# Attention projection stored without x and evacuated by ScalarE, residual added in the feed-forward stage

## The chip, the cores and the metric

The kernel runs on all 8 cores of one Trainium2 chip, one batch row (4096 positions of 1024 channels) on each core, with no exchange between cores. The metric is the device time of the slowest core in microseconds (us). A measurement of this kernel can tell about 2% from no change.

## What is computed

One adaLN layer. Cut to what matters here:

```
h = layernorm(x) * (1 + ca) + sa
z = causal_conv4(h @ in_proj_w)           # value part, gate part, 32 score columns
y = weighted cumulative sums of poly(z_v) * cos / sin(z_v * theta), divided by their
    cumulative weight, per-head rms norm, times W_re / W_im
x = x + ga * ((y * silu(z_gate)) @ out_proj_w)
h = layernorm(x) * (1 + cb) + sb
x = x + gb * ffn(h)      # two linear layers, weights ternary, activations 8 bit, gelu between
```

The first `x +` is the sum that the change moves. The scale `ga` is folded into the projection's weights.

## The kernel before

It has three stages after a setup. **Stage A** (attention) goes over 8 tiles `t` of 512 positions, and in each over 8 chunks `oc` of 128 channels. A software pipeline is written out by hand: one loop over steps `g` = 8t + oc, on every engine the same, and in a step each engine does its part for several chunks at different depth. Engines run their lists in order and meet only at semaphores. **The weight stage** reads w1 and w2, quantizes them and keeps them on the chip. **Stage B** (feed-forward) goes over 32 row tiles of 128 rows.

A step of stage A, engine by engine:

- VectorE (`a_vector`): `av_r` (L655, opens a step), the convolution `av_conv` (L663), `av_scan` (L685, L691, the scan L697, L701), in oc 0 to 3 `av_xn` (L616, normalises 128 rows of the next tile's x), `av_poly` (L673, then L676, which reads what TensorE spread into psRp), `av_yg` (L709). In oc 5 and 6 the next tile's weights (`av_pw`, `av_den`), in oc 0 `av_sarg` (L717).
- ScalarE (`a_scalar`): `aa_sincos` (L821, L824), `aa_gate` (L813), `aa_phi` (L834, L840), `aa_z` (copies of psZv and psZg, L800, L801, L807), in oc 7, 0, 1 and 2 the statistics `aa_stat` (L777, L780), and the squares `aa_sq` (L850, L853).
- TensorE (`a_tensor`): `ap_w` (L957, L960 into psYa, L967 into psQ, which waits for the squares), `ap_gc` (L935, gate convolution), `ap_rp` (L945, head weights spread into psRp), `ap_z` (L918), `ap_zg` (L927).
- GpSimd (`a_gpsimd`): the halo copies (L545, L548), the scan's carry (L554, L557) and the layer norm's arithmetic `ag_ln` (L564 to L583).

The **tail** of a tile stands in the steps of the next one. `ap_sr` (L980) spreads the per-head norm factors into psX and `av_u` (L724) multiplies the gates by them: eight head products, four in oc 1 and four in oc 2. Then `ap_o` (L990) multiplies by the projection weights, 8 matmuls for each of 8 blocks `q` of 128 rows by 512 columns, and `av_res` (L730) adds psX to the block of x that lies in `xr[q]`: four blocks in oc 3, four in oc 4. psX has two buffers, so each `ap_sr` or `ap_o` waits until VectorE has read the block two before it. SP requests the eight blocks of x in oc 1 (`a_xload`) and stores them to the DRAM tensor `xmid` in oc 3 and 4 (`a_store`).

In stage B, `b_load` fetches row tile u of `xmid` into one of four buffers `xs`. VectorE does `bv_out(i-2)` (L1406), `bv_stats(i+1)` (L1332), four `bv_gin` (L1369) with `bv_max` between them, `bv_ln` (L1343, L1347), `bv_q1` and `bv_back`. SP issues the transposes `b_t1` (q1f) and `b_t2` (q2f), the store and the next load. TensorE does `bp_w1` (L1477, 64 matmuls) and `bp_w2` (L1492, 64) in turn. GpSimd computes the layer norm's factor between `bv_stats` and L1347 and adds b2 (L1219).

The row tiles' pipeline on SP before the change:

```
for i in range(NU + 1):
    if i + 1 < NU: b_t1(e, i + 1)
    if i < NU:     b_t2(e, i)
    if i:          b_store(e, i - 1)
    if i and i - 1 + NXS < NU: b_load(e, i - 1 + NXS)
```

## Time and profile before

| | |
|---|---|
| median of 3 runs | 2603.17 us (2602.86 to 2746.03) |
| the profiled execution | 2601.53 us |
| its span on the slowest core (core 2) | 2600.0 us |
| spans of the eight cores | 2592.3 to 2600.0 us |
| busy share of the span | TensorE 79%, VectorE 75%, ScalarE 53%, GpSimd 31% |
| stage A | about 229 to 1473 us |
| weight stage | about 1473 to 1691 us |
| stage B | about 1691 to 2600 us |

Times in the profile count from the span's start on core 2. The span is 1.5 us below the execution's own time. "Idle before" is the time an engine stood still just ahead of an instruction, and what follows the arrow is what ended that idle time.

### The profile page before, as it was taken

The numbers are of one execution on the slowest core, as the hardware profiler recorded it, in microseconds if no ns is written. First come the engines' busy times: TensorE is split into PE (matmuls) and PEld (weight loads), VectorE is DVE, ScalarE is ACT, GpSimd is POOL, SyncE is SP. The second block draws the span as 40 slices with busy tenths as digits, with TensorE's granted clock in tenths as the row PEclk, the third lists the DMA queues.
The fourth block names the chain that finished last, engine by engine and source line by source line (L and its number), as shares of the span: only waits on it lengthen the run. The fifth ranks groups of instructions, "written<-read, shape, count | busy, mean of one in ns | idle before, by whom it ended". The sixth has DMA issues, their size and how long they took to land.

```text
span 2600.0 us, 30707 instructions; the slowest of 8 cores (2592.3 to 2600.0 us)
## 1 busy us (share of the span) xinstructions
PE 2058.8 (79%) x8370; PEld 883.4 (34%) x8370; DVE 1953.7 (75%) x2060; ACT 1389.7 (53%) x1550; POOL 804.1 (31%) x1538
## 2 busy tenths in 40 slices
PE   5827778878788887978897500279999999999998
PEld 0202333434333343433333200034444444444443
DVE  0236888898989989898999249877777777777773
ACT  0026787787878778687785144534333333333331
POOL 0014425152342514225000000144444444444441
PEclk9768888989898998989998655679999999999999
DMA  9731203122040322203012377123343333333432
GB/s 243 252 100 30 57 13 84 59 68 76 22 101 29 83 65 66 78 22 86 33 45 70 107 229 241 53 51 80 82 102 75 86 96 78 87 92 77 97 74 61
DMA packets 254889, 224.46 MB, mean 86 GB/s; under 512 B 206408, under 2 KB 206537, under 8 KB 250494
## 3 DMA queue, kind: packets, MB, share of 16 engines
q1 hardware_dynamic: 251662, 211.08, 30.4%
q0 software_dynamic: 3056, 11.40, 2.0%
q8 instruction: 69, 1.13, 0.2%
q14 instruction: 102, 0.84, 0.1%
HBM read 144.12 MB, written 33.57 MB: 68 GB/s over the span
## 4 chain that ended last, share of the span: by engine, by line
PE 58%; DVE 16%; DVEq 7%; DMA 6%; issue 5%; ACT 4%; ACTq 2%; SPq 1%; POOLq 1%; POOL 0%
PE psO L1492 17%; PE psH L1477 17%; PE psZg L935 5%; DVE So L697 5%; PE psX L990 4%; PE psQ L967 4%; DVE SC L685 2%; DMA wst<-w1T 2%; PE psX L980 2%; PE psZv L918 2%; DVE cv L663 2%; PE psZg L927 2%; DVEq L667 2%; DVEq L1148 2%; DMA wmh<-wmod 1%
## 5 line engine op out<-in xcount | busy, mean ns | idle before, releaser
L1477 PE MATMUL psH<-w1q,q1f 128*128 128x512 bf16 x2048 | 454.9, 383 | 61.8 <-ACTq L1453 33.9
L1492 PE MATMUL psO<-w2q,q2f 128*128 128x512 bf16 x2048 | 448.7, 380 | 7.0 <-DMA q2f<-q2h 7.0
L1451 ACT ACTIVATE h_act<-psH 128x1024 bf16<-128x1024 f32 x128 | 131.0, 1023 | 535.7 <-DVEq L1373 530.9
L1477 PEld LDWEIGHTS psH<-w1q,q1f 128*128 128x128 bf16 x2048 | 201.7, 99 | 309.8 <-issue 72.9
L697 DVE TENSOR_TENSOR_SCAN So<-mask,psm 128x2063 bf16<-128x2063 bf16 x64 | 285.3, 4458 | 13.2 <-issue 13.1
L1492 PEld LDWEIGHTS psO<-w2q,q2f 128*128 128x128 bf16 x2048 | 200.9, 98 | 249.6 <-issue 9.4
L967 PE MATMUL psQ<-sq,gs_sb 128*32 128x512 bf16 x512 | 174.7, 503 | 125.7 <-ACT sq L853 125.7
L935 PE MATMUL psZg<-zg,dg 128*128 128x512 f32 x512 | 247.8, 628 | 9.9 <-POOLq L549 9.7
L545 POOL COPY zv<-halo 128x3 f32<-128x3 f32 x64 | 20.4, 319 | 716.3 <-ACT zg L807 715.9
L1369 DVE SCALAR_TENSOR_TENSOR psH<-psH,cB,b1B 128x1024 f32<-128x1024 f32 x128 | 165.2, 1290 | 36.6 <-PE psH L1477 28.1
L1377 DVE TENSOR_REDUCE cB<-h_act 128x1 f32<-128x1024 bf16 x128 | 156.1, 1220 | 24.4 <-issue 24.4
L834 ACT ACTIVATE phi<-cv,th_sb 128x512 int32<-128x512 f32 x256 | 162.9, 709 | 0.0
L685 DVE TENSOR_TENSOR SC<-SC,g_bf 128x4096 bf16<-128x4096 bf16 x64 | 146.7, 2292 | 15.9 <-issue 15.2
L663 DVE SCALAR_TENSOR_TENSOR cv<-zv,wcv_sb,cv 128x512 f32<-128x512 f32 x192 | 144.3, 752 | 12.2 <-POOLq L549 1.6
L935 PEld LDWEIGHTS psZg<-zg,dg 128*128 128x128 f32 x512 | 97.3, 201 | 145.5 <-issue 145.5
L580 POOL TENSOR_SCALAR lnc<-lnc 128x1 f32<-128x1 f32 x64 | 141.9, 2218 | 11.7 <-issue 11.7
L1200 POOL TENSOR_SCALAR cB<-cB 128x1 f32<-128x1 f32 x192 | 133.8, 697 | 33.8 <-issue 33.8
L1454 ACT ACTIVATE junk<-h_act 128x1024 bf16<-128x1024 bf16 x128 | 135.3, 1057 | 12.9
L821 ACT ACTIVATE SC<-phi 128x2048 bf16<-128x2048 int16 x64 | 122.3, 1911 | 36.8 <-PE psYa L960 33.6
L957 PE MATMUL psYa<-SC,bd_sb 128*128 128x256 bf16 x512 | 78.1, 304 | 76.5 <-DVE SC L701 76.5
L850 ACT ACTIVATE sq<-So 128x2048 bf16<-128x2048 bf16 x64 | 122.4, 1913 | 18.3 <-DVEq L700 13.5
L967 PEld LDWEIGHTS psQ<-sq,gs_sb 128*32 128x32 bf16 x512 | 55.5, 117 | 221.4 <-issue 200.4
(193 smaller groups left out, 3424.5 us busy)
## 6 DMA issues: line engine op xcount, KB each, us to landing
wmh<-wmod SPq DMA_DIRECT2D x16, 1536.0 KB, 32.0
x_sb<-x SPq DMA_DIRECT2D x32, 512.0 KB, 4.9
dg<-gdiag SPq DMA_DIRECT2D x64, 256.0 KB, 3.6
xr<-x SPq DMA_DIRECT2D x64, 256.0 KB, 7.6
xmid<-xr SPq DMA_DIRECT2D x64, 256.0 KB, 3.1
wst<-w1T SPq DMA_DIRECT2D x16, 1024.0 KB, 6.5
wst<-w2T SPq DMA_DIRECT2D x16, 1024.0 KB, 5.5
x_sb<-xmid SPq DMA_DIRECT2D x16, 512.0 KB, 3.2
```

The lines of the kernel that those rows point to most:

```text
L580: e.tensor_scalar(out=w_, in0=r_, scalar1=r_, scalar2=n_, op0=ALU.mult, op1=ALU.mult)
L663: e.scalar_tensor_tensor(out=two(cv_sb[b][:]), in0=dei(zv_sb[b][:, d:d + T]), scalar=wcv_sb[:, oc * 4 + d:oc * 4 + d + 1], in1=two(cv_sb[b ...
L685: e.tensor_tensor(out=sc, in0=sc, in1=g_bf[b][:].unsqueeze(1).broadcast_to([128, 8, T]), op=ALU.mult)
L697: e.tensor_tensor_scan(out=So[b][:, 0:8 * SL - 1], data0=mask[:, 1:8 * SL], data1=psm[:, 1:8 * SL], initial=0.0, op0=ALU.mult, op1=ALU.add)
L834: i = e.activation(out=phi[:, m * T:(m + 1) * T], in_=cv_sb[b][:], func=AF.Copy, scale=col(th_sb, oc * 4 + m))
L935: i = e.matmul(psZg[:], dg_sb[G % 2][:, d * 128:(d + 1) * 128], zg_sb[G % 2][:, d:d + T], start=(d == 0), stop=(d == 3))
L967: i = e.matmul(psQ[K:2 * K, :], gs_sb[:, oc * K:(oc + 1) * K], sq[:, k * T:(k + 1) * T], start=(oc == 0 and k == 0), stop=(oc == 7 and k = ...
L1369: e.scalar_tensor_tensor(out=slot(u, p), in0=slot(u, p), scalar=col(cB[u % 4], 13), in1=b1B[:, p * D:(p + 1) * D], op0=ALU.mult, op1=ALU.add)
L1377: e.reduce_max(out=col(cB[u % 4], 28 + p), in_=h_act[:, p * D:(p + 1) * D], axis=AX, apply_absolute_value=True)
L1454: e.activation(out=junk[:], in_=h_act[:, p * D:(p + 1) * D], func=AF.Square, accum_out=col(cB[u % 4], 20 + p))
L1477: i = e.matmul(ph, q1f[:, fc * 128:(fc + 1) * 128], w1q[:, fc * FF + n0:fc * FF + n0 + 512], start=(fc == 0), stop=(fc == 7))
L1492: i = e.matmul(ph, q2f[:, fc * 128:(fc + 1) * 128], w2q[:, fc * D + nn * 512:fc * D + (nn + 1) * 512], start=(fc == 0), stop=(fc == 31))
```

## The change

- `xr` (eight blocks) and the loads of x in stage A go. Four buffers `po` take their place.
- ScalarE copies each projected block from psX to `po` (`aa_po`), in the step after its matmuls; VectorE's `av_res` goes. SP stores `po` to `xmid`, which now holds the projection alone.
- The head products move from oc 1 and 2 to oc 2 and 3. The projection moves from oc 3 and 4 (four blocks each) to oc 4 to 7 (two blocks each), at the end of TensorE's step. The copies stand in oc 5, 6, 7 and 0, the stores too. The ring of gate buffers grows from 16 to 18.
- On TensorE `ap_rp` moves from before `ap_z` to behind `ap_zg`. On ScalarE `aa_s` moves behind `aa_sincos`.
- In stage B `b_load` reads x, a new `b_proj` reads row tile u of `xmid` into the single buffer `pj`, requested one row tile ahead, and `bv_stats` begins with x = x + pj on VectorE.

```diff
-    NGATE = 16
+    NGATE = 18
+    NPO = 4
...
-            xr = [sb(f"xr{i}", (128, 512), F32, SA) for i in range(8)]
+            po = [sb(f"po{i}", (128, 512), F32, SA) for i in range(NPO)]
...
-            def a_xload(e, t, q):
...
             def a_store(e, t, q):
                 rows, cols = half(t, q)
-                e.wait_ge(v_res, 8 * t + q + 1)
-                e.dma_start(out=xmid[rows, cols], in_=xr[q][:]).then_inc(d_st[q], 16)
+                e.wait_ge(a_po, 8 * t + q + 1)
+                e.dma_start(out=xmid[rows, cols], in_=po[q % NPO][:]) \
+                    .then_inc(d_st[q % NPO], 16)
...
-                    if oc == 1 and 1 <= t <= NT:
-                        for q in range(8):
-                            a_xload(e, t - 1, q)
-                    if oc in (3, 4) and 1 <= t <= NT:
-                        for q in range(4 * (oc - 3), 4 * (oc - 2)):
-                            a_store(e, t - 1, q)
+                    tp, k = divmod(g - 13, 8)
+                    if 0 <= tp < NT and k < 4:
+                        a_store(e, tp, 2 * k)
+                        a_store(e, tp, 2 * k + 1)
...
+            def aa_po(e, t, q):
+                k = 8 * t + q
+                e.wait_ge(p_op, k + 1)
+                if k >= NPO:
+                    e.wait_ge(d_st[q % NPO], 16 * (k // NPO))
+                e.copy(out=po[q % NPO][:], in_=psX[q % 2][:]).then_inc(a_po, 1)
...
+                    if 0 <= g + 1 < NG:
+                        aa_sincos(e, g + 1)
                     if oc == 1 and 1 <= t <= NT:
                         aa_s(e, t - 1)
-                    if 0 <= g + 1 < NG:
-                        aa_sincos(e, g + 1)
                     if oc == 6 and t + 1 < NT:
                         aa_pw(e, t + 1)
+                    tp, k = divmod(g - 13, 8)
+                    if 0 <= tp < NT and k < 4:
+                        aa_po(e, tp, 2 * k)
+                        aa_po(e, tp, 2 * k + 1)
...
             def b_load(e, u):
...
+                e.dma_start(out=xs[u % NXS][:], in_=ap["x"][u * 128:(u + 1) * 128, :]) \
                     .then_inc(d_m[u % NXS], 16)
+
+            def b_proj(e, u):
+                if u:
+                    e.wait_ge(v_x, u)
+                e.dma_start(out=pj[:], in_=xmid[u * 128:(u + 1) * 128, :]) \
+                    .then_inc(d_pj, 16)
...
             def b_sync(e):
                 for u in range(min(NXS, NU)):
                     b_load(e, u)
+                b_proj(e, 0)
+                b_proj(e, 1)
                 b_t1(e, 0)
                 for i in range(NU + 1):
                     if i + 1 < NU:
                         b_t1(e, i + 1)
+                    if i + 2 < NU:
+                        b_proj(e, i + 2)
                     if i < NU:
                         b_t2(e, i)
...
                 e.wait_ge(d_m[u % NXS], 16 * (u // NXS + 1))
+                e.wait_ge(d_pj, 16 * (u + 1))
+                e.tensor_tensor(out=x[:], in0=x[:], in1=pj[:], op=ALU.add)
+                e.drain().then_inc(v_x, 1)
                 e.bn_stats(out=bnst[:, 0:6], in_=x[:, 0:512])
```

Two places show how the rows move. VectorE in stage A, step oc 3 from its `av_xn` on and step oc 4 from the last part of its `av_scan` on, before:

```order
L616 TENSOR_SCALAR xnbf<-x_sb,lnc 128x1024
L730 TENSOR_TENSOR xr<-xr,psX 128x512 x2
L673 TENSOR_TENSOR pol<-cv,pol 128x512
L676 SCALAR_TENSOR_TENSOR g_bf<-pol,w,psRp 128x512
L709 TENSOR_TENSOR gate<-psYa,gate 128x512
L730 TENSOR_TENSOR xr<-xr,psX 128x512 x2
...
L701 TENSOR_TENSOR SC<-SC,So 128x8x256
L730 TENSOR_TENSOR xr<-xr,psX 128x512 x2
L673 TENSOR_TENSOR pol<-cv,pol 128x512
L676 SCALAR_TENSOR_TENSOR g_bf<-pol,w,psRp 128x512
L709 TENSOR_TENSOR gate<-psYa,gate 128x512
L730 TENSOR_TENSOR xr<-xr,psX 128x512 x2
```

and after (L717 is now the head product `av_u`):

```order
L609 TENSOR_SCALAR xnbf<-x_sb,lnc 128x1024
L717 TENSOR_TENSOR gate<-psX,gate 128x512 x2
L666 TENSOR_TENSOR pol<-cv,pol 128x512
L669 SCALAR_TENSOR_TENSOR g_bf<-pol,w,psRp 128x512
L702 TENSOR_TENSOR gate<-psYa,gate 128x512
L717 TENSOR_TENSOR gate<-psX,gate 128x512 x2
...
L694 TENSOR_TENSOR SC<-SC,So 128x8x256
L666 TENSOR_TENSOR pol<-cv,pol 128x512
L669 SCALAR_TENSOR_TENSOR g_bf<-pol,w,psRp 128x512
L702 TENSOR_TENSOR gate<-psYa,gate 128x512
```

The four additions of oc 3 gave way to four head products, and oc 4 has neither. TensorE in a step with head products, from the gate convolution on, before (the last row is the first of the next step):

```order
L935 MATMUL psZg<-zg,dg 128x512 x4
L945 MATMUL psRp<-pwdd,sel_sb 128x512
L918 MATMUL psZv<-hbf,win 128x512 x8
L980 MATMUL psX<-srdd,sel_sb 128x512 x2
L927 MATMUL psZg<-hbf,win 128x512 x8
L980 MATMUL psX<-srdd,sel_sb 128x512 x2
L957 MATMUL psYa<-SC,bd_sb 128x256 x8
```

and after:

```order
L927 MATMUL psZg<-zg,dg 128x512 x4
L910 MATMUL psZv<-hbf,win 128x512 x8
L972 MATMUL psX<-srdd,sel_sb 128x512 x2
L919 MATMUL psZg<-hbf,win 128x512 x8
L937 MATMUL psRp<-pwdd,sel_sb 128x512
L972 MATMUL psX<-srdd,sel_sb 128x512 x2
L949 MATMUL psYa<-SC,bd_sb 128x256 x8
```

The spreading into psRp, which VectorE's `av_poly` of the same step waits for, stood directly behind the gate convolution and now stands behind `ap_z`, a pair of head spreads and `ap_zg`.

## Rows read from the trace of the kernel before

**Rows 1.** Busy time of each engine in a stretch of stage A.
```profile
core 2: us, PE busy (x) PEld busy (x) DVE busy (x) ACT busy (x) POOL busy (x), PEclk, DMA share, GB/s
600.00:1000.00 400.00, 340.43 (x1300) 147.49 (x1298) 352.51 (x309) 315.60 (x335) 123.86 (x212) 0.92 0.22 59
```

**Rows 2.** VectorE in order of time: the instruction that opens a step of stage A.
```profile
start us, us, engine line op out<-in xcount [idle before <-releaser]
...
823.24 1.23 DVE L655 TENSOR_SCALAR phi<-phi 128x2048 int32<-128x2048 int16 x1 [0.26 <-issue]
...
839.04 1.22 DVE L655 TENSOR_SCALAR phi<-phi 128x2048 int32<-128x2048 int16 x1
...
856.41 1.23 DVE L655 TENSOR_SCALAR phi<-phi 128x2048 int32<-128x2048 int16 x1
...
875.75 1.22 DVE L655 TENSOR_SCALAR phi<-phi 128x2048 int32<-128x2048 int16 x1
...
896.45 1.22 DVE L655 TENSOR_SCALAR phi<-phi 128x2048 int32<-128x2048 int16 x1
...
938.80 1.22 DVE L655 TENSOR_SCALAR phi<-phi 128x2048 int32<-128x2048 int16 x1
...
993.02 1.22 DVE L655 TENSOR_SCALAR phi<-phi 128x2048 int32<-128x2048 int16 x1
...
1303.41 1.22 DVE L655 TENSOR_SCALAR phi<-phi 128x2048 int32<-128x2048 int16 x1
...
1394.34 1.22 DVE L655 TENSOR_SCALAR phi<-phi 128x2048 int32<-128x2048 int16 x1
```

**Rows 3.** VectorE inside two of these steps, same view.
```profile
837.43 0.75 DVE L676 SCALAR_TENSOR_TENSOR g_bf<-pol,w,psRp 128x512 bf16<-128x512 f32 x1
...
870.89 1.29 DVE L724 TENSOR_TENSOR gate<-psX,gate 128x512 bf16<-128x512 f32 x2 [0.30 <-issue]
```

**Rows 4.** Groups of VectorE instructions: count, busy us, mean ns, idle before.
```profile
L730 DVE TENSOR_TENSOR xr<-xr,psX 128x512 f32<-128x512 f32 x64 | 43.2, 685 | 38.2 <-PE psX L990 38.2
...
L1343 DVE SCALAR_TENSOR_TENSOR hln<-xs,cB,cb1B 128x1024 f32<-128x1024 f32 x16 | 20.8, 1301 | 3.4 <-issue 3.4
```

**Rows 5.** TensorE in order of time, in steps oc 2 and oc 3 and one later.
```profile
880.18 3.34 PE L967 MATMUL psQ<-sq,gs_sb 128*32 128x512 bf16 x8 [3.28 <-ACT sq L853]
...
887.09 1.16 PE L945 MATMUL psRp<-pwdd,sel_sb 32*128 32x512 f32 x2
...
890.01 1.98 PE L980 MATMUL psX<-srdd,sel_sb 32*128 32x512 f32 x4
...
900.88 3.23 PE L967 MATMUL psQ<-sq,gs_sb 128*32 128x512 bf16 x8 [3.28 <-ACT sq L853]
...
921.00 1.90 PE L967 MATMUL psQ<-sq,gs_sb 128*32 128x512 bf16 x8
```

**Rows 6.** ScalarE in order of time: two gates and a copy from PSUM.
```profile
887.31 0.69 ACT L813 ACTIVATE gate<-psZg,cbv_sb 128x512 bf16<-128x512 f32 x1 [3.46 <-PE psZg L935]
...
893.97 0.58 ACT L807 COPY zg<-psZg 128x512 f32<-128x512 f32 x1 [1.43 <-PE psZg L927]
...
947.41 0.69 ACT L813 ACTIVATE gate<-psZg,cbv_sb 128x512 bf16<-128x512 f32 x1 [1.75 <-PE psZg L935]
```

**Rows 7.** Order of time, VectorE's scan and GpSimd beside it in stage A.
```profile
883.38 4.46 DVE L697 TENSOR_TENSOR_SCAN So<-mask,psm 128x2063 bf16<-128x2063 bf16 x1 [0.21 <-issue]
...
883.48 4.51 POOL L580 TENSOR_SCALAR lnc<-lnc 128x1 f32<-128x1 f32 x1 [0.17 <-issue]
```

**Rows 8.** Order of time in stage B: TensorE twice, SP, VectorE.
```profile
1713.67 16.80 PE L1477 MATMUL psH<-w1q,q1f 128*128 128x512 bf16 x64 [10.48 <-DMA q1f<-q1h]
...
2048.01 12.25 PE L1477 MATMUL psH<-w1q,q1f 128*128 128x512 bf16 x56
...
2040.69 1.23 SPq L1286 DMA_TRANSPOSE q1f<-q1h  x1
...
2048.42 1.28 DVE L1406 SCALAR_TENSOR_TENSOR xs<-psO,cB,xs 128x1024 f32<-128x1024 f32 x1 [2.60 <-PE psO L1492]
```

**Rows 9.** Issue to landing: the transposes of q1f, and all loads of line 1273.
```profile
q1f<-q1h SPq DMA_TRANSPOSE x31, 3.1
...
DMA to landing us min/median/max: 3.1/3.3/9.5
```

More of the change, by code:

```diff
@@ L508, in a_sync @@
                 a_diag(e, 1)
-                for g in range(-3, NG + 5):
+                for g in range(-3, NG + 9):
                     t, oc = divmod(g, 8)
@@ L999, in a_tensor @@
                 e.wait_ge(pre_v, 1)
-                for g in range(-3, NG + 5):
+                for g in range(-3, NG + 9):
                     t, oc = divmod(g, 8)
```

71 lines of the change are left out of this document (28 added, 43 removed).

## The prediction

> **What bounds the kernel now.** I read the busy time by stage first. In stage A VectorE is busy 352.5 of 400 us, TensorE 340.4, ScalarE 315.6 [rows 1]. Three engines that close together say little, so the next view is VectorE in order of time: in a whole tile (839.04 to 993.02, 154.0 us [rows 2]) it hardly stands still outside the gaps of 0.2 to 0.3 us between its own instructions, except where it waits for a block in psX. So VectorE's list sets the pace of stage A and a step lasts as long as what stands in it. The bare step, oc 7, takes 839.04 - 823.24 = 15.8 us. Those with a tail in them take more: oc 1 19.3, oc 2 20.7, oc 3 and 4 together 42.35 us [rows 2]. The 64 residual additions cost 43.2 us of work and 38.2 us of waiting for the projection's matmuls [rows 4].
>
> Stage B is different. Its matmuls follow each other without idle time ahead of them (64 of w2, then 64 of w1), and VectorE's first instruction for a row tile waits 2.60 us for TensorE [rows 8]. TensorE sets the pace there, and VectorE has room.
>
> **The change in stage A, step by step.** Let T be the start of VectorE's step.
>
> oc 1: loses four head products. A pair takes 1.2 us (0.6 each, 1.29 us busy with the overlap [rows 3]), so 2.4 us go: 19.3 becomes 16.9, a gain of 2.4. What is left in it over the bare step, 1.1 us, is the x normalisation with its short wait.
>
> oc 3 and 4: they lose eight additions and their waits, and oc 3 gets four head products. After: 15.8 + 1.1 + 2.4 = 19.3 for oc 3, 15.8 for oc 4, together 35.1 against 42.35 us, a gain of 7.25. In oc 4 TensorE is then not late: it has 16 projection matmuls where it had 32.
>
> oc 2: keeps four head products, so 19.3 us of its own, but here a new wait comes. The spreading into psRp moves behind `ap_zg`, and VectorE's L676 needs it. In the bare step L676 starts at 837.43 - 823.24 = 14.2 [rows 3, 2]. In oc 2 the x normalisation (1.1) and one pair of head products (1.2) stand ahead: it wants psRp at T + 16.5. When is it there? Before, TensorE begins psQ at 880.18, when ScalarE's squares are done, needs 3.34 us for it, and starts psRp at 887.09, which leaves 3.6 for the gate convolution [rows 5]. Without the head products in oc 1, ScalarE's copy of psZg there loses its wait for TensorE. I take 1.2 us for it, by the same copy's 1.43 us in oc 2 [rows 6], so psQ begins at 879.0, while T is 856.41 + 16.9 = 873.3. From 879.0: psQ 3.3, gate convolution 3.6, then `ap_z` 1.8 (890.01 - 887.09 less psRp's 1.1), two head spreads 1.9, `ap_zg` 1.8 as `ap_z`, psRp 1.1 [rows 5]. That ends at 892.5 = T + 19.2, so VectorE waits 2.7 us. Step oc 2 becomes 19.3 + 2.7 = 22.0 against 20.7: a loss of 1.3. Behind it ScalarE no longer lags, so in oc 3 psRp comes at about the time it is wanted, and I add nothing.
>
> oc 5, 6, 7 and 0: VectorE's part is unchanged. The new work is ScalarE's two copies a step, 0.58 us each by a copy of the same shape [rows 6]. They stand just ahead of the gate, which idles 1.75 us until the gate convolution has ended (947.41 [rows 6]), so 1.2 us fit. If that cover is gone, they cost up to 1.2 us in each of four steps. The projection's 16 matmuls (3.5 us by 64 that fill 13.8 us [rows 8]) stand at the end of TensorE's step, where it otherwise waits for VectorE's even half of the scan. The stores stand on SP behind `a_diag` and in oc 0 behind the transpose and the x request; what is queued behind a store is next step's transpose, which VectorE releases ten us later. The eight x loads of a tile go; nothing waited for them.
>
> Per tile: 2.4 - 1.3 + 7.25 = 8.35 us. Six tiles have this form: 50.1 us. The last has no x normalisation or statistics. Its oc 0 to 4 take 1394.34 - 1303.41 = 90.9 us [rows 2]; after, five bare steps (79.0), 0.8 for `av_sarg` and eight head products (4.8) make 84.6, a gain of 6.3. After the last step the tail runs alone, and TensorE sets its pace then as now: nothing. Stage A: -56.4 us.
>
> **Stage B.** Each row tile gets an addition of 128x1024 fp32 numbers from SBUF. The profile has no such instruction. The nearest has the same shape and two SBUF operands, 1.30 us [rows 4]. Two additions of half the size at 0.685 give 1.4 [rows 4], a pair of head products 1.2 from start to start. I take 1.3, bounded by these two. In the steady state that is hidden: from here on VectorE's list shifts by 1.3 us, but its 2.60 us wait for TensorE shrinks to 1.3 [rows 8]. Next late would be q1f: its transpose is issued at 2040.69, lands 3.1 us later and is wanted at 2048.01 [rows 8, 9]. So 4.2 us of slack become 2.9. The projection's rows are requested right behind that transpose, at 2043.2 with the shift, and wanted after L1406, at 2049.6: 6.4 us for a load whose like lands in 3.3 [rows 9]. In the start-up it is not hidden. VectorE makes the first row tile, then w2's quantization, then the second tile, and TensorE waits 10.48 us for the second q1f [rows 8]: two additions, 2.6 us. The first projection load queues as the fifth behind four that took up to 9.5 us [rows 9]: 0.4 us more, bounded by 0 and 3. Stage B: +3.0.
>
> **Sum.** The profiled execution took 2601.5 us, 1.7 below the median of the runs. 2601.5 - 56.4 + 3.0 = 2548 us. About 2% is what a measurement of this kernel can tell from no change; 2% below the median is 2551, so the forecast lies just beyond it.
>
> **Rivals.**
>
> 1. psRp on time. TensorE's granted clock is 0.92 in stage A [rows 1]; psQ takes 3.3 us right after an idle time and 1.90 where TensorE came straight from other work [rows 5]. The projection spread over four steps makes such idle times shorter. Then the 2.7 us of oc 2 go in six tiles: 16 us, 2532 us. Against it: in oc 1 and 2 TensorE still waits longer than before for the squares. One more thing hangs here, the x normalisation of oc 2, released by GpSimd. With T 2.4 us earlier and its input only 1.2 earlier it would wait 1.2 us more, 7 us in six tiles. But GpSimd's L580, 0.1 us behind the scan's start, took 4.51 us beside its 4.46 [rows 7], so GpSimd's end moves with VectorE's scan and I add nothing. The Trainium skill (SBUF — State Buffer, "Who interferes with whom") says of such a pair that a VectorE instruction with two SBUF inputs and a GpSimd instruction that reads SBUF exclude each other for a whole instruction; the trace agrees, 4.51 against 4.46 us.
>
> 2. ScalarE and TensorE take over as the bound. The circle squares, psQ, gate convolution, gate, copies, statistics, squares took 900.88 - 880.18 = 20.7 us in oc 2 [rows 5], without the 1.43 us wait 19.3. If it held in all four steps with statistics (oc 7, 0, 1, 2; mine are 15.8, 17.4, 16.9, 22.0, sum 72.1) they would take 77.2: 5.1 us a tile, 31 in six, 2579 us. For it: ScalarE gets more work and the pace rises. Against it: oc 7 and oc 0 take 15.8 and 17.4 us today with the same circle, as it is entered with slack.
>
> 3. Slower than before: the projection's rows come late. `pj` is a single buffer, so its load can't be asked for earlier, and it queues on SP behind the transpose. With a landing of L us, VectorE waits L - 6.4, and TensorE is short of q1f by L - 6.4 + 1.3 - 4.2 = L - 9.3 in each of 31 row tiles. It decides from L = 11.0 us (1.7 x 31 = 53). At 11.5 the time is 2548 + 31 x 2.2 = 2616 us. Against it: loads of this size land in 3.3 us, 9.5 at most with four at once [rows 9].
>
> **How the numbers follow.** Forecast 0.57, rival 1 0.18, rival 2 0.18, rival 3 0.04, mixtures of none 0.03. The forecast's own range is 2538 to 2560 us: the 2.7 us of oc 2 may be 1 or 4, the copies partly uncovered. The whole range, 2530 to 2578, takes in rival 1 and nearly all of rival 2. Faster by over 2% is rival 1 and six tenths of the forecast's case, 0.52. Slower is rival 3, 0.04. The rest, 0.44, is within 2%.
>
> **What would show it.** In the profile after: L655 starts about 145.6 us apart from tile to tile (154.0 now), oc 2 near 22 us with L676's psRp wait of 2 to 3 us in it, oc 4 near 15.8. ScalarE's `po` copies near 0.58 us, with the gate's wait behind them shorter but there. In stage B 27.6 us a row tile still, no new idle time of TensorE ahead of w1, and L1406's wait near 1.3. I am wrong if the new addition waits for a DMA, if the tile in stage A is over 150 us, or if psRp is never waited for.

## The result, and the profile after

The changed kernel takes 2561.23 us (median of 4 runs, 2559.64 to 2562.77) beside 2603.02 for the kernel before on the same chip: a ratio of 0.9841, 95% interval 0.9822 to 0.9860. The forecast was 2548, the range 2530 to 2578. The time lies 13 us above the forecast and within the range. The gain is 1.6%, where the forecast had put it just beyond 2%. Ratios here and below compare undisturbed executions only, a few of the medians include disturbed ones.

The profiled execution took 2559.64 us. Two of its eight cores, from the view of spans (us from the first to the last instruction, mean granted TensorE clock): the one that was slowest before, and the slowest now.

```profile
core 2: 2548.8 us, clock 0.902
core 3: 2558.1 us, clock 0.896
```

Core 2 fell from 2600.0 to 2548.8, by 51.2 us. But core 3 is the slowest now, and from slowest to slowest only 41.9 us went. Busy time by stretch in the changed kernel on core 3, with the columns of [rows 1]; the first stretch lies in stage A, the second in stage B:

```profile
core 3: us, PE busy (x) PEld busy (x) DVE busy (x) ACT busy (x) POOL busy (x), PEclk, DMA share, GB/s
600.00:1000.00 400.00, 342.84 (x1341) 149.90 (x1339) 356.90 (x302) 341.52 (x374) 133.97 (x224) 0.94 0.19 51
1900.00:2200.00 300.00, 300.00 (x1392) 135.98 (x1391) 243.60 (x316) 108.27 (x154) 130.57 (x286) 1.00 0.44 105
```

In stage A ScalarE went from 315.6 to 341.5 of 400 us and is now about as busy as TensorE. In stage B TensorE has no idle time at all.

**A whole tile of core 2**, VectorE in order of time after the change. L648 opens a step (L655 in [rows 2]), L609 is the x normalisation, L669 the instruction that reads psRp:

```profile
819.73 1.22 DVE L648 TENSOR_SCALAR phi<-phi 128x2048 int32<-128x2048 int16 x1
...
837.46 1.23 DVE L648 TENSOR_SCALAR phi<-phi 128x2048 int32<-128x2048 int16 x1
...
854.38 1.22 DVE L648 TENSOR_SCALAR phi<-phi 128x2048 int32<-128x2048 int16 x1
...
869.12 0.81 DVE L609 TENSOR_SCALAR xnbf<-x_sb,lnc 128x1024 bf16<-128x1024 f32 x1 [1.30 <-POOLq L579]
...
874.10 0.75 DVE L669 SCALAR_TENSOR_TENSOR g_bf<-pol,w,psRp 128x512 bf16<-128x512 f32 x1 [1.64 <-PE psRp L937]
...
876.90 1.22 DVE L648 TENSOR_SCALAR phi<-phi 128x2048 int32<-128x2048 int16 x1
...
894.07 0.75 DVE L669 SCALAR_TENSOR_TENSOR g_bf<-pol,w,psRp 128x512 bf16<-128x512 f32 x1 [1.18 <-PE psRp L937]
...
912.87 1.22 DVE L648 TENSOR_SCALAR phi<-phi 128x2048 int32<-128x2048 int16 x1
...
967.06 1.22 DVE L648 TENSOR_SCALAR phi<-phi 128x2048 int32<-128x2048 int16 x1
```

The tile takes 147.3 us (967.06 - 819.73) where it took 154.0 [rows 2]. Differences of neighbouring L648 rows give the steps:

| step | before | predicted | after, core 2 |
|---|---|---|---|
| oc 0 | 17.4 | 17.4 | 17.7 |
| oc 1 | 19.3 | 16.9 | 16.9 |
| oc 2 | 20.7 | 22.0 | 22.5 |
| oc 3 and 4 | 42.35 | 35.1 | 36.0 |
| oc 5 to 7 | 54.2 | 54.2 | 54.2 |

**The same tile on core 3.** It takes 971.55 - 821.24 = 150.3 us, 3.0 more than on core 2. Its oc 1 alone is 3.3 us longer (838.94 to 859.16, 20.2 us), by a wait for ScalarE's `pol`:

```profile
821.24 1.22 DVE L648 TENSOR_SCALAR phi<-phi 128x2048 int32<-128x2048 int16 x1
...
838.94 1.23 DVE L648 TENSOR_SCALAR phi<-phi 128x2048 int32<-128x2048 int16 x1
...
856.71 0.69 DVE L666 TENSOR_TENSOR pol<-cv,pol 128x512 f32<-128x512 f32 x1 [3.15 <-ACT pol L821]
...
859.16 1.22 DVE L648 TENSOR_SCALAR phi<-phi 128x2048 int32<-128x2048 int16 x1
...
971.55 1.22 DVE L648 TENSOR_SCALAR phi<-phi 128x2048 int32<-128x2048 int16 x1
```

Before, the third to sixth tile took the same time on all eight cores, to 0.1 us. Now the third to seventh tile of the eight cores, forty in all, take 145.3 to 151.5 us: eight of them 149.8 and more, called long here, 26 up to 147.3, and six 148.2 to 148.4. Where the long ones stand differs from core to core: cores 2 and 5 have none, core 3 ends with three, and the other five have one each.

**TensorE in oc 2 of core 2**, in order of time, answers to [rows 5]:

```profile
859.79 3.57 PE L959 MATMUL psQ<-sq,gs_sb 128*32 128x512 bf16 x8 [6.36 <-ACT sq L834]
863.29 4.14 PE L927 MATMUL psZg<-zg,dg 128*128 128x512 f32 x8
...
872.83 1.16 PE L937 MATMUL psRp<-pwdd,sel_sb 32*128 32x512 f32 x2
```

and the granted clock there, by stretch: 0.50, the lower of the two levels (1.2 of 2.4 GHz), while psQ ran, and mixed in the gate convolution.

```profile
859.80:863.30 3.50, 3.50 (x9) 1.01 (x9) 3.15 (x3) 3.50 (x2) 3.10 (x4) 0.50 0.00 0
863.30:867.40 4.10, 4.10 (x9) 1.82 (x10) 3.98 (x2) 0.14 (x1) 3.92 (x2) 0.89 0.00 0
```

**Groups** of the changed kernel (count, busy us, mean ns, idle before), which answer to [rows 4] and [rows 6]:

```profile
L860 ACT COPY po<-psX 128x512 f32<-128x512 f32 x64 | 34.5, 584 | 30.7 <-PE psX L982 27.0 <-issue 3.5
L669 DVE SCALAR_TENSOR_TENSOR g_bf<-pol,w,psRp 128x512 bf16<-128x512 f32 x64 | 47.9, 748 | 21.7 <-PE psRp L937 14.1
L1337 DVE TENSOR_TENSOR xs<-xs,pj 128x1024 f32<-128x1024 f32 x16 | 19.4, 1215 | 0.0
```

ScalarE's copy takes 0.58 us where VectorE's addition took 0.685. The new addition in stage B takes 1.215 us and waits for nothing.

**Stage B**, order of time on core 3; answers to [rows 8]:

```profile
1671.98 16.63 PE L1484 MATMUL psH<-w1q,q1f 128*128 128x512 bf16 x64 [10.46 <-DMA q1f<-q1h]
...
1946.17 0.51 SPq L1273 DMA_DIRECT2D pj<-xmid  x1
...
1951.31 1.28 DVE L1413 SCALAR_TENSOR_TENSOR x_sb<-psO,cB,x_sb 128x1024 f32<-128x1024 f32 x1 [1.33 <-PE psO L1499]
```

VectorE's wait for psO shrank from 2.60 to 1.33 us (0.9 to 1.3 us in the other row tiles, in more than half of which the profile puts it down to GpSimd), and `pj` is asked for at 1946.17, 6.3 us before the addition that follows this row.

**Three parts of the span.** To compare kernels on all cores I cut each span at the start of VectorE's last step in stage A and at TensorE's second w1 matmul (L1477, L1484), which follow from rows as those above. Means over the eight cores of the profiled execution, in us:

| kernel | to the last step | from there to the second w1 matmul (least to most) | from there to the end |
|---|---|---|---|
| before | 1409.7 | 299.3 (296.1 to 303.5) | 886.6 |
| after | 1365.8 | 300.2 (297.8 to 304.1) | 886.4 |
| copies by VectorE | 1399.4 | 305.1 (302.0 to 310.2) | 886.7 |
| gate of oc 6 first | 1361.9 | 304.5 (298.8 to 309.6) | 886.2 |
| psRp in the middle | 1362.2 | 300.4 (296.7 to 304.0) | 886.6 |
| idle times filled | 1348.5 | 302.7 (298.1 to 306.9) | 886.4 |
| more filling | 1343.8 | 300.4 (296.5 to 302.9) | 886.6 |

The middle part, the tail and the weights' stage, differs by 6 to 10 us between the cores of one execution, and by 5 us in its mean between kernels that are alike in it. It blurs what a few us in stage A are worth. The last part is the same in all.

### The profile page after: what moved, and what is told of

Read it like the earlier page. It is cut to its first block, busy times and chain, and to the rows that moved or that the text cites. A ratio compares the mean times of both kernels' runs of the same rounds, so it can differ in the third digit from the quotient of the medians.

```text
span 2558.1 us, 30731 instructions; the slowest of 8 cores (2547.6 to 2558.1 us)
## 1 busy us (share of the span) xinstructions
PE 2041.5 (80%) x8370; PEld 881.4 (34%) x8370; DVE 1947.8 (76%) x2028; ACT 1422.5 (56%) x1614; POOL 798.6 (31%) x1538
## 4 chain that ended last, share of the span: by engine, by line
PE 53%; DVE 16%; ACT 8%; DVEq 6%; DMA 6%; issue 6%; ACTq 2%; SPq 2%; POOLq 1%; POOL 0%
PE psO L1499 17%; PE psH L1484 17%; PE psZg L927 6%; DVE So L690 5%; PE psQ L959 4%; DVE SC L678 2%; ACT sq L834 2%; DMA wst<-w1T 2%; PE psX L972 2%; DVE cv L656 2%; ACT phi L815 2%; DVEq L667 2%; DMA wmh<-wmod 1%; PE psR L311 1%; PE psX L982 1%
## 5 line engine op out<-in xcount | busy, mean ns | idle before, releaser
L1484 PE MATMUL psH<-w1q,q1f 128*128 128x512 bf16 x2048 | 454.9, 383 | 64.1 <-ACTq L1460 35.1
L1484 PEld LDWEIGHTS psH<-w1q,q1f 128*128 128x128 bf16 x2048 | 202.3, 99 | 311.4 <-issue 75.0
L927 PE MATMUL psZg<-zg,dg 128*128 128x512 f32 x512 | 257.9, 649 | 12.9 <-POOLq L542 9.6
L959 PE MATMUL psQ<-sq,gs_sb 128*32 128x512 bf16 x512 | 152.9, 452 | 132.5 <-ACT sq L834 132.5
L927 PEld LDWEIGHTS psZg<-zg,dg 128*128 128x128 f32 x512 | 101.4, 210 | 154.0 <-issue 154.0
L802 ACT ACTIVATE SC<-phi 128x2048 bf16<-128x2048 int16 x64 | 122.3, 1911 | 39.9 <-PE psYa L952 35.9
L1461 ACT ACTIVATE junk<-h_act 128x1024 bf16<-128x1024 bf16 x128 | 135.3, 1057 | 13.7 <-issue 1.1
L919 PE MATMUL psZg<-hbf,win 128*128 128x512 bf16 x512 | 123.6, 385 | 21.9 <-ACT gate L794 21.9
L831 ACT ACTIVATE sq<-So 128x2048 bf16<-128x2048 bf16 x64 | 122.4, 1913 | 17.2 <-DVEq L693 12.1
L982 PE MATMUL psX<-wout,gate 128*128 128x512 bf16 x512 | 124.0, 399 | 3.6 <-ACT po L860 2.7
L805 ACT ACTIVATE SC<-phi 128x2048 bf16<-128x2048 int16 x64 | 121.4, 1896 | 9.6 <-DVE phi L648 9.6
```

Source lines behind the costliest of these rows:

```text
L927: i = e.matmul(psZg[:], dg_sb[G % 2][:, d * 128:(d + 1) * 128], zg_sb[G % 2][:, d:d + T], start=(d == 0), stop=(d == 3))
L959: i = e.matmul(psQ[K:2 * K, :], gs_sb[:, oc * K:(oc + 1) * K], sq[:, k * T:(k + 1) * T], start=(oc == 0 and k == 0), stop=(oc == 7 and k = ...
L982: i = e.matmul(psX[q % 2][:], gate[(8 * t + j) % NGATE][:, s * 128:(s + 1) * 128], wout_bf[j][:, hf * 512:(hf + 1) * 512], start=(j == 0), ...
L1461: e.activation(out=junk[:], in_=h_act[:, p * D:(p + 1) * D], func=AF.Square, accum_out=col(cB[u % 4], 20 + p))
L1484: i = e.matmul(ph, q1f[:, fc * 128:(fc + 1) * 128], w1q[:, fc * FF + n0:fc * FF + n0 + 512], start=(fc == 0), stop=(fc == 7))
```

## The experiments

All ratios are to the kernel before, as that of the change (0.9841).

### The spreading into psRp in its old place

```diff
                         ap_gc(e, g + 2)
+                        ap_rp(e, g + 2)
...
-                        if half_ == 0 and 0 <= g + 2 < NG:
-                            ap_rp(e, g + 2)
```

> The changed kernel with one part undone: the spreading into psRp stands ahead of ap_z again, as before the change. Theory (psRp comes late where head products stand in the step): the waits of VectorE's L669 for psRp (14.1 us in 11 places after the change) go, step oc 2 falls from 22.3 to about 20 us, oc 3 from 19.7 to 19.3, the time from 2561 to about 2545 us. Rival (the place of psRp does not matter, since ScalarE and TensorE are behind anyway in oc 1 to 3): the wait moves to ScalarE's pol or copies, the tile stays at 147 to 150 us and the time within 5 us of 2561.

Measured: 2564.77 us, ratio 0.9851 (0.9838 to 0.9864). VectorE's waits for psRp are gone, and the time isn't better: over the forty tiles oc 2 has a median of 21.7 us, down from 22.4, and oc 3 one of 20.9, up from 19.7. In 600 to 1210 us VectorE's head products on core 2 now wait 12.5 us for psX, where they waited 1.6. The order of TensorE's list moved the wait, it didn't remove it.

### ScalarE's copies behind its phase

```diff
-                    tp, k = divmod(g - 13, 8)
-                    if 0 <= tp < NT and k < 4:
-                        aa_po(e, tp, 2 * k)
-                        aa_po(e, tp, 2 * k + 1)
                     if 0 <= g + 2 < NG:
                         aa_gate(e, g + 2)
                         aa_phi(e, g + 2)
+                    tp, k = divmod(g - 13, 8)
+                    if 0 <= tp < NT and k < 4:
+                        aa_po(e, tp, 2 * k)
+                        aa_po(e, tp, 2 * k + 1)
```

> The changed kernel with ScalarE's two copies moved behind aa_phi, so that the gate does not wait for them. Theory (in oc 6 the copies and two table loads make the gate late, TensorE waits 2 to 3 us for it, its granted clock falls in some of the tiles, ScalarE then waits 3.2 us for psYa and VectorE 3.2 us for pol in oc 1 of the next tile): TensorE's wait before ap_zg in oc 6 falls by 1 us, the dip in the clock there goes, every core has tiles of about 147 us, the slowest core gains 5 to 10 us: about 2553 us. Rival (the copies are covered and the dips come from elsewhere, for instance from the wait for the squares): tiles of 150 us stay on some cores, time within 3 us of 2561, or longer by up to 8 us as the copies now delay the squares.

Measured: 2577.14 us, ratio 0.9897 (0.9884 to 0.9910). That is 24 us above the theory's 2553, and 8 above the rival's upper end. From the third on, every tile of every core takes 149.8 to 150.8 us, with `pol` late in oc 1 as on core 3 above. VectorE's row of it, core 2:

```profile
865.89 0.69 DVE L666 TENSOR_TENSOR pol<-cv,pol 128x512 f32<-128x512 f32 x1 [2.76 <-ACT pol L821]
```

So the copies cost 16 us more behind `aa_phi` than ahead of the gate. There they stand in front of ScalarE's copies of psZv and psZg, the statistics and the squares, and push them back. The trace shows what became late: psQ of oc 0 takes 2.7 to 3.5 us in all forty tiles, where it takes 1.89 in the changed kernel.

### The copies by VectorE

```diff
-                        aa_po(e, tp, 2 * k)
-                        aa_po(e, tp, 2 * k + 1)
...
+                    tp, k = divmod(g - 13, 8)
+                    if 0 <= tp < NT and k < 4:
+                        av_po(e, tp, 2 * k)
+                        av_po(e, tp, 2 * k + 1)
                     if 0 <= g + 2 < NG:
                         av_poly(e, g + 2)
```

> The changed kernel with the copies from psX to po on VectorE, in the steps and order of the changed kernel, ScalarE without them. It tells the part of the engine from the part of the new placement. Theory (VectorE sets the pace, and each of its instructions counts in full): eight copies at 0.6 us add 4.8 us a tile in seven tiles, 34 us, less the 3 to 10 us that the uncovered copies on ScalarE cost: about 2588 us, 13 to 15 us less than before the change, which is then what the waits for the projection were worth. Rival (the gain comes from the placement alone, the engine hardly matters): within 10 us of 2561.

Measured: 2601.53 us, ratio 0.9998 (0.9989 to 1.0008): no gain is left in the time, where the theory had 13 to 15 us. The copy's group:

```profile
L725 DVE COPY po<-psX 128x512 f32<-128x512 f32 x64 | 41.5, 683 | 13.7 <-PE psX L989 13.7
```

It waits 13.7 us where the additions waited 38.2 [rows 4], and stage A's last step comes 10 us earlier than before in the mean (1399.4 and 1409.7). That much is what the new places give in all. It isn't a gain of every tile: the third to sixth take 153.6 us in the mean, as against 153.7 before, and the 10 us lie in the second, the seventh and the last. Stage B's start-up takes 2.4 of it back, and the middle part was longer in this execution. The change has 44 us there, so 34 of them are the engine on which the copy runs, as the theory had it.

### Both of the first two edits

> The changed kernel with psRp ahead of ap_z and ScalarE's copies behind aa_phi, both together. Theory (two separate losses that add): about 2540 us, every tile about 144 us. Rival (both act on the same circle of ScalarE and TensorE, so the second gives nothing): as the better one of the two alone.

Measured: ratio 0.9932 (0.9917 to 0.9947), about 2585 us; from the third on the tiles take 150 to 154 us. Neither the theory (2540) nor the rival (the better one of the two alone, 2565) held: together they are worse than either.

### Stage B without the addition

```diff
-                e.tensor_tensor(out=x[:], in0=x[:], in1=pj[:], op=ALU.add)
```

> The changed kernel without the addition of the projection in the feed-forward stage (x alone goes on; the load of pj and its wait stay). Theory (hidden in the steady state, exposed twice in the start-up): 2.5 us less than the changed kernel, about 2558.5 us, a row tile stays at 27.6 us, VectorE's wait for psO there grows from 1.3 to 2.6 us. Rival (part of it is exposed in each row tile): 10 us or more less.

Measured: 2559.89 us, ratio 0.9828 (0.9784 to 0.9871). The interval of about 11 us on each side holds both 0 and the 2.5 us of the start-up, so the time can't tell them apart. The profiled execution can. TensorE's wait ahead of the first w1 matmul is 17.2 us on most cores (18.5 or more with the addition), and from there to the second it takes 62.9 to 63.1 us on the eight cores (64.4 or 64.5): 1.3 and 1.5 us for the two additions of the start-up. VectorE's wait for psO is 2.60 us again, and a row tile takes 27.6 us with and without the addition. From the second w1 matmul to the end it is 886.5 us in the mean, and 886.4 with the addition: the steady state pays nothing for it, where 32 of 1.2 us would be 39 us.

### Stage B with three additions

```diff
                 e.tensor_tensor(out=x[:], in0=x[:], in1=pj[:], op=ALU.add)
+                for _ in range(2):
+                    e.drain()
+                    e.tensor_tensor(out=x[:], in0=x[:], in1=pj[:], op=ALU.add)
```

> The changed kernel with the addition made three times (x + 3 pj), 2.6 us more on VectorE in each row tile. Theory (slack of q1f's transpose left after the change is 2.9 us, VectorE's own idle time in a row tile 1.3 us for psO and about 3 us of gaps): VectorE's wait for psO goes, its list grows by 1.3 us beyond a row tile of 27.6 us, so stage B runs at VectorE's pace, about 28.5 to 29 us a row tile, 30 to 40 us in 31, and 5.2 us in the start-up: about 2600 us. Rival (the slack is the whole of VectorE's unbusy time, 5 us a row tile, so TensorE keeps the pace): 5.2 us more alone, about 2566 us.

Measured: 2600.43 us, ratio 0.9997 (0.9973 to 1.0021), 39 us above the change. VectorE, and TensorE with its new wait, in order of time:

```profile
1911.26 1.28 DVE L1416 SCALAR_TENSOR_TENSOR xs<-psO,cB,xs 128x1024 f32<-128x1024 f32 x1
...
1940.08 1.28 DVE L1416 SCALAR_TENSOR_TENSOR x_sb<-psO,cB,x_sb 128x1024 f32<-128x1024 f32 x1
```

```profile
1949.69 3.61 PE L1487 MATMUL psH<-w1q,q1f 128*128 128x512 bf16 x16 [0.85 <-ACTq L1463]
```

VectorE's wait for psO is gone (L1416 has none), and a row tile takes 28.8 us (1940.08 - 1911.26) instead of 27.6. The two extra additions stand in a row of 2.53 us; 1.33 of it went into the wait that was there, 1.2 came on top. So the slack read from one wait in the trace was nearly all the slack there is.

### The gate of oc 6 ahead of `aa_pw`

On core 3, ScalarE and TensorE in oc 6 ahead of the tile shown above:

```profile
790.73 1.28 ACT L841 ACT_TABLE_LOAD   x1 [0.23 <-issue]
...
792.56 1.04 ACT L860 COPY po<-psX 128x512 f32<-128x512 f32 x2
793.62 1.28 ACT L794 ACT_TABLE_LOAD   x1
794.91 0.69 ACT L794 ACTIVATE gate<-psZg,cbv_sb 128x512 bf16<-128x512 f32 x1
```

```profile
795.75 2.62 PE L919 MATMUL psZg<-hbf,win 128*128 128x512 bf16 x8 [2.64 <-ACT gate L794]
...
800.30 5.23 PE L982 MATMUL psX<-wout,gate 128*128 128x512 bf16 x16
```

Two table loads and the copies stand between the sines and the gate, TensorE waits 2.64 us, and the projection behind it takes 5.23 us where it takes 3.63 on core 2 in the same step:

```profile
797.14 3.63 PE L982 MATMUL psX<-wout,gate 128*128 128x512 bf16 x16
```

The granted clock in the two, core 3 (a mixture of the two levels) and then core 2:

```profile
800.30:805.50 5.20, 5.20 (x19) 2.09 (x19) 4.36 (x8) 3.93 (x3) 1.34 (x6) 0.68 0.00 0
797.20:800.80 3.60, 3.60 (x19) 1.70 (x19) 3.24 (x4) 3.60 (x5) 1.08 (x5) 1.00 0.00 0
```

Before the change TensorE did not wait there (oc 6 on core 2):

```profile
967.91 1.89 PE L927 MATMUL psZg<-hbf,win 128*128 128x512 bf16 x8
```

I took the slow projection for the cause of the late `pol`. The profiled execution bears it out on all cores. Of the forty tiles, the eight long ones are those, and only those, ahead of which the projection of oc 6 takes 5.23 to 5.54 us. Ahead of the other 32 it takes 3.63. psQ of oc 0 runs at full speed (1.89 us) in all forty, but in the eight it stands behind an idle time of 2.92 or 2.93 us, and in the others behind one of 1.3 to 2.6.

```diff
-                    if oc == 6 and t + 1 < NT:
-                        aa_pw(e, t + 1)
...
                         aa_gate(e, g + 2)
+                    if oc == 6 and t + 1 < NT:
+                        aa_pw(e, t + 1)
```

> The changed kernel with ScalarE's `aa_pw` (two table loads around it, 1.28 us each, and 0.63 us) moved behind the gate in oc 6. Theory: on the slowest core the gate in oc 6 comes 3.2 us too late for TensorE's `ap_zg` (a wait of 2.64 us), TensorE's clock falls in that wait, the projection's 16 matmuls take 5.2 us where they took 3.6, and ScalarE stays late until oc 1, where VectorE waits 3.15 us for `pol`. With the gate ahead, the tiles of 150 us become 146.8: five tiles of 3.2 us on that core, about 2550 us in all. Rival: ScalarE is late in oc 1 through its whole list, with four pairs of copies in it, and not through oc 6: tiles of 150 us stay, 2559 to 2564 us.

Measured: 2559.84 us, ratio 0.9834 (0.9820 to 0.9847). The projection in oc 6 takes 3.63 us in all forty tiles, and starts some three us earlier. Core 3 has no long tile any more and reaches its last step at 1364.0 instead of 1372.9. But cores 0, 2, 4 and 6 have one tile of 149.6 or 149.7 each, the mean moves by 4 us only, and the time of the run doesn't follow: the middle part was 309.6 us on core 3, the most of all. The 2550 of the theory is missed, and the tiles of 150 us that it meant are gone. So the late gate was behind the changed kernel's long tiles, but it isn't the only way to one. The four that came up begin in oc 0, with psQ at the low clock, which no long tile of the changed kernel has. Core 2 of this run has a short and a long tile of this second form, one after the other. TensorE's psQ and gate convolution in oc 0 of the short one, and of the long one:

```profile
966.78 2.54 PE L960 MATMUL psQ<-sq,gs_sb 128*32 128x512 bf16 x8 [0.69 <-ACT sq L834]
969.24 3.70 PE L928 MATMUL psZg<-zg,dg 128*128 128x512 f32 x8
...
1113.49 3.57 PE L960 MATMUL psQ<-sq,gs_sb 128*32 128x512 bf16 x8 [0.95 <-ACT sq L834]
1116.99 4.34 PE L928 MATMUL psZg<-zg,dg 128*128 128x512 f32 x8
```

Both begin 1.2 us behind the step's start (965.58 and 1112.27), with ScalarE's list level to 0.02 us up to there. The long one is 1.7 us later after these two groups, which differ in the clock alone:

```profile
966.80:969.20 2.40, 2.40 (x8) 0.81 (x8) 2.18 (x3) 2.40 (x2) 1.81 (x5) 0.72 0.00 0
969.20:972.80 3.60, 3.60 (x10) 1.54 (x10) 3.29 (x2) 2.31 (x3) 3.26 (x3) 1.00 0.00 0
...
1113.50:1117.00 3.50, 3.50 (x9) 1.00 (x9) 3.12 (x4) 3.50 (x2) 2.45 (x6) 0.50 0.03 7
1117.00:1121.20 4.20, 4.20 (x10) 1.90 (x10) 3.85 (x3) 1.22 (x3) 2.68 (x2) 0.84 0.00 0
```

The gate waits for the gate convolution, the squares come 1.7 us later, TensorE stands still 5.71 us for them instead of 4.03, and `pol` is 3.09 us late in oc 1. That gave the theory of the last two experiments, though it was read from the second form.

### The copies cut to 8 columns

```diff
-                e.copy(out=po[q % NPO][:], in_=psX[q % 2][:]).then_inc(a_po, 1)
+                c = 512 if k < NPO else 8
+                e.copy(out=po[q % NPO][:, 0:c], in_=psX[q % 2][:, 0:c]).then_inc(a_po, 1)
```

> The changed kernel with ScalarE's projection copies cut to 8 of 512 columns from the fifth block on (the rest of xmid's content is left out). Theory: a copy of 0.58 us lies in the gate's idle time in oc 5, 7 and 0, and only in oc 6 does its microsecond count: the slowest core's tiles fall from 150 to about 148 us at most, the others by nothing: 2550 to 2558 us. Rival: ScalarE's list binds in all four steps: 0.8 us or so for each of four steps in seven tiles, 22 us: about 2540 us.

Measured: ratio 0.9830 (0.9815 to 0.9845), with 2557.05 us for the profiled execution. A pair of copies takes 0.30 us instead of 1.07. That is worth 2 or 3 us by the ratio, which the intervals don't tell from nothing. The rival of 2540 is out: ScalarE's list as such isn't the bound. Each core still has a tile of 148 us and more behind its second.

### The spreading into psRp between `ap_z` and the head spreads

```diff
+                    if 0 <= g + 2 < NG:
+                        ap_rp(e, g + 2)
                     for half_ in range(2):
...
-                        if half_ == 0 and 0 <= g + 2 < NG:
-                            ap_rp(e, g + 2)
```

> The changed kernel with `ap_rp` between `ap_z` and the first head spreads, 1.9 + 1.8 us of matmuls earlier than behind `ap_zg`. Theory of a hidden order: VectorE's waits for psRp (1.6 us in oc 2, 0.9 in oc 3) go and nothing takes their place, as `ap_z` isn't delayed: 2.5 us in six tiles, about 2546 us. Rival, from the run with psRp in front of `ap_z` (2565 us): what stands behind it is 1.1 us late, VectorE's head products wait for psX and ScalarE's copy for psZg: 2558 to 2565 us.

Measured: 2558.08 us, ratio 0.9833 (0.9820 to 0.9847). Again nobody waits for psRp, and again something else is late. Two rows from oc 2 of core 2:

```profile
1013.54 0.81 DVE L609 TENSOR_SCALAR xnbf<-x_sb,lnc 128x1024 bf16<-128x1024 f32 x1 [1.65 <-POOLq L579]
1014.75 0.69 DVE L717 TENSOR_TENSOR gate<-psX,gate 128x512 bf16<-128x512 f32 x1 [0.39 <-PE psX L972]
```

The wait of 1.65 us for GpSimd stands in the same tile of the changed kernel, too. What is new are the waits of the head products for psX: 6.6 us in 600 to 1210 us of core 2, where they were 1.6. oc 2 falls from 22.4 to 21.5 us, and oc 3 and 4 rise from 35.7 to 36.7. What did change is that no tile is long: from the third on all but three, on core 5, take 146.6 to 147.3 us. TensorE's wait for the gate in oc 6 is 0.8 to 1.2 us here, and no projection takes over 3.9. The last step comes 3.6 us earlier in the mean and on the slowest core 6.5 us (1366.4 for 1372.9); the time of the run follows by 3 us at most, with the middle part's spread of 7 us on top of either.

### This and the gate of oc 6 ahead of `aa_pw`

> The gate of oc 6 ahead of `aa_pw` and `ap_rp` between `ap_z` and the head spreads, both. If both single gains are real and apart, the sum of them: about 2535 us. If only the gate's counts: about 2550. If ScalarE and TensorE form the bound, neither: 2559 to 2564.

Measured: ratio 0.9908 (0.9876 to 0.9940), 2574.93 us for the profiled execution. None of the three expectations held. From the third tile on each tile of each core takes 149.6 to 150.6 us: the two edits that did nothing alone, together, fix a long form. It is the second one, with psQ of oc 0 at 3.2 to 3.5 us in all forty tiles. On core 2 psQ of oc 0 takes 3.53 us behind an idle time of 2.48 us there, and 1.89 us behind 1.39 in the run before. Why the squares come 1.1 us later in one than in the other I haven't settled.

### TensorE's idle times filled

```diff
                 i.then_inc(p_wm, 1)
+                for _ in range({0: 8, 1: 20, 2: 8}.get(oc, 0) if G > 2 else 0):
+                    e.matmul(psQ[0:K, :], gs_sb[:, 0:K], wout_bf[0][:, 0:512],
+                             start=True, stop=True)
                 e.wait_ge(a_sq, G + 1)
```

> The changed kernel with matmuls of no use (constant operands, into unused rows of psQ's bank) between psYa and psQ of the steps in which TensorE stands still for the squares: 8, 20 and 8 for the products of oc 0, 1 and 2. Each takes 0.22 us at the high clock, so they fit in idle times of 1.8 to 5.9, 6.4 and 2.7 us. Theory: the slow psQ (3.57 us where it takes 1.89 after other work) and gate convolution (4.1 and more where it takes 3.70) behind such an idle time are what makes some tiles 150 us and oc 2 22.4 us. With the idle time filled psQ takes 1.9 us, the 150 us tiles go, and psRp's wait of 1.6 us in oc 2 goes too: tiles of 144.5 to 146 us on all cores, 2540 to 2550 us in all. Rival: the times of psQ follow from something else than TensorE's idle time, or VectorE's own list carries the tile: 2556 to 2564 us. If the filling ends after the squares: slower than 2564.

Measured: 2551.45 us, ratio 0.9801 (0.9785 to 0.9816), just above the theory's 2540 to 2550. TensorE in oc 2 of core 2, the first group being the filling:

```profile
991.24 4.49 PE L956 MATMUL psQ<-wout,gs_sb 128*32 128x512 bf16 x20
996.95 1.89 PE L962 MATMUL psQ<-sq,gs_sb 128*32 128x512 bf16 x8 [1.22 <-ACT sq L834]
998.76 3.70 PE L927 MATMUL psZg<-zg,dg 128*128 128x512 f32 x8
```

psQ takes 1.89 us where it took 3.57, the gate convolution 3.70 where it took 4.14. The waits for psRp of all 64 instructions fall from 14.1 to 2.8 us:

```profile
L669 DVE SCALAR_TENSOR_TENSOR g_bf<-pol,w,psRp 128x512 bf16<-128x512 f32 x64 | 47.9, 748 | 11.3 <-PE psRp L937 2.8
```

and oc 2 is 19.6 to 20.7 us, down from 22.4. More work on TensorE, no work less anywhere, and the kernel is faster. The Trainium skill (TensorE: Matmul & The Clock Gate, "Why this matters for your kernels") advises against long idle gaps between bursts of matmuls for the sake of the clock. The trace agrees where the gap was 6.36 us: 1.89 against 3.57 us for the same eight matmuls. The long tiles did not go. Thirteen of the forty take 146.3 to 148.6 us, and again they are exactly those behind a slow projection in oc 6 (4.98 to 5.43 us). The other 27 take 142.6 to 144.2. So the filling shortens either kind of tile by some 3 us and leaves the cause of the long ones alone.

### More filling

```diff
+                for _ in range({7: 6, 0: 8}.get(oc, 0) if G > 2 else 0):
+                    e.matmul(psQ[0:K, :], gs_sb[:, 0:K], wout_bf[0][:, 0:512],
+                             start=True, stop=True)
                 e.wait_ge(v_even, G + 1)
```

> The kernel with the filling matmuls, and 6 and 8 more of them ahead of psYa of the products of oc 7 and oc 0, where TensorE still waits 1.5 and 2.5 us for the even half of the scan. Theory: these gaps are what is left of the low clock (psYa of oc 0 takes 1.56 to 1.87 us and its second half 1.7 to 1.9 where both take 1.05), and with them filled all tiles are 142.5 to 144 us: 2542 to 2550 us. Rival: VectorE's list carries the tile now, and the last pieces of low clock lie beside it: 2549 to 2554 us as before. A filling that ends after the scan's even half delays psYa, and ScalarE's next cosines and sines wait for psYa: above 2554.

Measured: 2541.28 us, ratio 0.9779 (0.9764 to 0.9793), below both kernels and below the rival's 2549. The waits for psRp are down to 1.1 us in all. "All tiles are 142.5 to 144 us" didn't hold, though the time came out within a microsecond of what that theory had: sixteen of the forty tiles take 145.4 to 147.9 us, each behind a projection of 5.3 us or more in oc 6, and the other 24 take 142.5 to 144.7. In the mean the forty are no shorter than with the first filling (144.9 and 144.6); the second tile of each core is, by 2 us. The two runs lie 10 us apart, their ratios 0.0022 or 6 us, the intervals just overlap, and 2 of these us are the middle part. How much the second filling is worth is therefore not shown.

TensorE's mean granted clock in 600 to 1000 us of core 2 is 0.95 in the changed kernel, 0.98 with the first filling and 0.97 with the second. It doesn't tell the second from the first. The half-speed time is small in either; what counts is where it lies.

## Why the prediction was right or wrong

**What bounds the kernel.** Right for stage B, as the three additions showed. For stage A it was right for the kernel before and only in part for the one after. "A step lasts as long as what stands in it" no longer holds when 7 us are taken from VectorE: in oc 1 of the long tiles, and in oc 2 and 3, the circle of squares, psQ, gate convolution and gate sets the end.

**oc 1, 2.4 us.** Right on core 2 (16.9 us), wrong on the slowest core in three of its tiles (20.2).

**oc 2, a loss of 1.3.** Right in sign and nearly in size: 22.5 against 22.0. Its parts were off. psRp came at 19.6 us of the step (19.2 forecast), but L669 waited 1.64 us, not 2.7, as the x normalisation had already waited 1.30 for GpSimd. Here I had set that wait at what it was and "added nothing", with GpSimd's end tied to VectorE's scan. It isn't: here it rose to 1.30 us, and to 1.65 in the next tile.

**oc 3 and 4, 7.25 us.** 36.0 on core 2, 0.9 above the forecast. "In oc 3 psRp comes at about the time it is wanted, and I add nothing" missed 1.18 us.

**oc 5, 6, 7 and 0 at nothing.** Right for oc 5 to 7 on VectorE; oc 0 is 0.36 us longer in this tile, and 17.4 us in the median of the forty, as before. For the copies it is nearly right: behind the phase they cost 16 us (2577 against 2561), cut to 8 columns they give back 2 or 3 at most. But the cover was read in oc 5 alone. In oc 6 and 7 of core 2 the gate has no wait left behind the copies, where "shorter but there" was forecast. And the other half of the step, the projection's 16 matmuls at 3.5 us at the end of TensorE's step, is what failed. In oc 6 a new wait of TensorE for the gate stands ahead of them, 2.64 us on core 3, which the prediction doesn't have, and in eight of forty tiles they then take 5.23 to 5.54 us.

**Sum of a tile.** 8.35 us forecast, 6.7 measured on core 2, 3.7 in the long tile of core 3.

**The step that failed** is the one that turned one tile of one core into stage A: "Six tiles have this form". It held before, with tiles alike to 0.1 us on all cores. After the change some tiles are long, by the slow projection in oc 6, and the metric is the core with most of them. In numbers: the start of the last VectorE step moved from 1410.1 (core 2, slowest before) to 1372.9 us (core 3, slowest now), 37.3 us where I had 56.4. On core 2 it moved by 48.4. So of the 19 us missed, 8 are the mis-sized terms of a tile and the start of the stage (1.4 us later than before), and 11 the core with long tiles.

**What made up for it.** The middle part took 303.5 us on the slowest core before, its longest of all cores, and 299.1 on the slowest after, though the additions of the start-up are in it. That is 4.4 us less where I had 3 more, and not the change's doing, as the means (299.3 and 300.2) show. I had taken the profiled core's as typical.

**Stage B, 3.0 us.** TensorE's wait ahead of the first w1 matmul grew from 17.44 to 18.51 us, and from there to the second it took 64.5 us for 63.2: 2.4 us. From the second to the end it is 886.3 us on the slowest core before and 886.1 after. So the addition is hidden in the steady state and costs two of itself in the start-up, as forecast; it took 1.215 us, not 1.3. L1413's wait of 1.33 is the 1.3 forecast, and `pj` never waited: its loads land in 4.6 us in the median, where 6.4 were there.

**The rivals.** Rival 1 (psRp on time) didn't happen here, but its mechanism is real: filling the idle times took the wait away and 2 to 2.5 us of oc 2 with it. It was argued for the wrong reason, since the spread projection doesn't shorten the idle time ahead of the squares. Rival 2 (ScalarE and TensorE take over) is what the long tiles are, and its mixture with the forecast gives the result. I gave each a case of its own and had hardly any room for a mixture by tiles. As I had priced it, in every tile and by the length of the circle alone, it is ruled out; the long tiles hang on where TensorE's clock is low. Rival 3 didn't come.

**The long tiles.** The count of the third to seventh tile on the eight cores, by the projection of oc 6 ahead of each; the first three kernels have the same stage A:

| kernel | behind a projection of 4.9 us or more | behind one of 3.63 us |
|---|---|---|
| after | 8, of 149.8 to 151.5 us | 32, of 145.3 to 148.4 us |
| without the addition | 9, of 149.8 to 150.3 us | 31, of 145.6 to 148.5 us |
| three additions | 7, of 149.9 to 150.3 us | 33, of 145.1 to 149.2 us |
| gate of oc 6 first | none | 40, of 144.8 to 149.7 us |
| copies cut to 8 columns | 4, of 148.6 to 149.5 us | 36, of 144.1 to 149.8 us |
| idle times filled | 13, of 146.3 to 148.6 us | 27, of 142.6 to 144.2 us |
| more filling | 16, of 145.4 to 147.9 us | 24, of 142.5 to 144.7 us |

Only with the short copies do the two groups overlap. So the changed kernel's long tiles are those with the slow projection. It needs TensorE's wait for the gate in oc 6: where the gate's new place has shortened that wait to 0.6 us or less, it never comes. A wait alone doesn't make a tile long, as the 32 have waits of the same length. The second form, with psQ of oc 0 slow, is what the copies behind the phase and the two edits together fall into.

**Still open.** What decides whether a wait in oc 6 is followed by a slow projection: the waits are 2.34 to 3.84 us ahead of the eight, and 1.95 to 3.95 ahead of the 32. In those the low clock can lie in the matmuls just ahead of the projection instead. Open as well is what brings the second form about, and what makes the tiles of 148 us. The gate of oc 6 first and the filling together, which by the table act on different things, were not tried, nor was the filling in the kernel before.
